# Pair 2 ahead of the table in the opening of a mixed-table FFN kernel

### Which function is being tuned?

```python
def _L0_cond_ref(x, condition, weights):      # x (128, 64, 1024), weights (16, 64, 64)
    W = weights[condition]
    return jnp.einsum('bct,bcd->bdt', x, W)

def _L0_ffn_ref(x, w_q, scale, bias):         # w_q (1024, 1024) int8
    w = w_q.astype(jnp.float16) * scale[None, :]
    out = jnp.einsum('bsi,io->bso', x, w)
    return out + bias

x = x + _L0_ffn_ref(_L0_cond_ref(x, itok_B_0_15, L0_cond_weights), L0_ffn_w_q, L0_ffn_scale, L0_ffn_bias)
```

### What does the change do?

On the load queue the four quarters of x of pair 2 go ahead of the two copies of the table. VectorE turns pair 2 ahead of its scaling of weight block 7, and ScalarE takes its high word ahead of widening block 7. GpSimd makes one of its two copies of the table's high words, waits for the table's low words, takes the low word of pair 2, and then makes the second copy.

```diff
@@ load queue
             for g in GROUPS:
                 load_half(1, g, BACK, s_xq[1])
+            load_quarters(2, 2)
             for b in range(BP):
                 sp.dma_start(table[rows(b), :, :], cond_w).then_inc(s_table, DMA)
             sp.dma_start(cond_sb[:, :], cond.rearrange("(a b) -> a b", a=1)).then_inc(s_cond, DMA)
-            load_quarters(2, 2)
             load_quarters(3, 3)
@@ GpSimd
-            pool.wait_ge(s_table, BP * DMA)
-            for at in (0, 2 * D):
+            def table_high(at):
+                pool.wait_ge(s_table, BP * DMA)
                 nc.gpsimd.tensor_copy(parts[:, :, at:at + D], table[:, :, :]).then_inc(s_thi, 1)
+
+            table_high(0)
+
+            pool.wait_ge(s_tlo, 1)
             take_low(2, THIRD)
+            table_high(2 * D)
             nc.gpsimd.memset(ones[:, :], ONE).then_inc(s_ones, 1)
@@ ScalarE
             widen(5)
             widen(6)
+            take_high(2, THIRD)
             widen(7)
-            take_high(2, THIRD)
@@ VectorE
-            for k in range(5, KT):
-                scale_w(k)
+            scale_w(5)
+            scale_w(6)
             dve.wait_ge(s_xtlo, 1)
             transpose(2, 2, 0, 0)
+            scale_w(7)
             dve.wait_ge(s_table, BP * DMA)
             dve.wait_ge(s_thi, 1)
             nc.vector.tensor_tensor(parts[:, :, D:2 * D], table[:, :, :], parts[:, :, 0:D].bitcast(fp32),
```

### What does the profiler show before the change?

One profiled execution on the slowest core, in us unless ns is written; L12 is line 12 of the kernel. 1 busy time (PEld: TensorE's weight loads), 2 busy tenths in 40 slices (PEclk: granted clock), 3 DMA queues, 4 the chain that ended last, 5 costly groups with the idle time before them and its releaser, 6 DMA issues.

```text
span 534.3 us, 9054 instructions
## 1 busy us (share of the span) xinstructions
PE 528.5 (99%) x2351; PEld 347.0 (65%) x2351; DVE 447.9 (84%) x555; ACT 455.9 (85%) x711; POOL 420.8 (79%) x268
## 2 busy tenths in 40 slices
PE   8999999999999999999999999999999999999997
PEld 4787666666666666666666666666666666666664
DVE  7888888888888888888888889888898888888874
ACT  6799898898888988988988988999989999898661
POOL 3548888787787887787887888899988999878783
PEclk9999999999999999999999999999999999999999
DMA  6987988877877778878779777788788797886756
GB/s 183 246 186 197 219 183 197 198 178 210 207 180 201 180 183 226 180 192 200 173 200 224 170 195 189 182 215 186 184 206 215 197 202 187 213 204 147 191 118 237
DMA packets 58764, 103.94 MB, mean 195 GB/s; under 512 B 6609, under 2 KB 41682, under 8 KB 58738
## 3 DMA queue, kind: packets, MB, share of 16 engines
q1 hardware_dynamic: 49058, 71.13, 42.5%
q0 software_dynamic: 8640, 31.46, 35.2%
q10 hardware_dynamic: 1040, 1.05, 0.6%
HBM read 69.01 MB, written 34.60 MB: 194 GB/s over the span
## 4 chain that ended last, share of the span: by engine, by line
PE 97%; ACTq 1%; ACT 1%; DVE 0%; issue 0%; DVEq 0%; POOL 0%; POOLq 0%
PE g_ps L833 40%; PE g_ps L840 38%; PE o_ps L911 11%; PE g_ps L820 8%; PE g_ps L931 0%; ACTq L543 0%; ACTq L537 0%; PE g_ps L862 0%; DVE gg L689 0%; ACT L548 0%; ACT w L520 0%; POOL xt_lo L421 0%; DVEq L142 0%; ACT gg L515 0%; ACT xt_hi L525 0%
## 5 line engine op out<-in xcount | busy, mean ns | idle before, releaser
L833 PE MATMUL g_ps<-w,xt_hi 128*128 128x512 f32 x928 | 245.5, 407 | 0.0
L840 PE MATMUL g_ps<-w,lo 128*128 128x512 f16 x928 | 211.1, 380 | 0.0
L689 DVE TENSOR_TENSOR gg<-g_ps,gg 64x512 fp32r<-64x512 f32 x248 | 170.8, 689 | 43.3 <-ACT gg L515 36.9
L833 PEld LDWEIGHTS g_ps<-w,xt_hi 128*128 128x128 f32 x928 | 174.6, 188 | 44.1
L515 ACT ACTIVATE gg<-g_ps 64x512 fp32r<-64x512 f32 x248 | 146.0, 589 | 51.8 <-PE g_ps L833 44.4
L380 POOL TENSOR_TENSOR res<-res,bias_bc 128x1024 f32<-128x1024 f32 x60 | 129.5, 2159 | 62.0 <-DVE res L717 61.7
L840 PEld LDWEIGHTS g_ps<-w,lo 128*128 128x128 f16 x928 | 84.1, 98 | 108.7 <-issue 16.0
L717 DVE TENSOR_TENSOR res<-o_ps,low 64x1024 f32<-64x1024 f32 x120 | 146.7, 1222 | 5.0 <-ACT low L532 1.4
L371 POOL TENSOR_TENSOR lo<-xt,xt_hi 128x1024 f16<-128x1024 f32 x58 | 146.0, 2517 | 2.1 <-ACT xt_hi L484 1.8
L532 ACT ACTIVATE low<-o_ps 64x1024 f32<-64x1024 f32 x124 | 125.2, 1010 | 6.1 <-PE o_ps L911 4.6
L683 DVE STREAM_TRANSPOSE xt<-xq 128x1024 f32<-128x1024 f32 x62 | 77.2, 1245 | 24.2 <-POOL xq L387 22.0
(11 more groups left out here) (55 smaller groups left out, 171.1 us busy)
## 6 DMA issues: line engine op xcount, KB each, us to landing
out_dram<-res SPq DMA_DIRECT2D x61, 512.0 KB, 3.2
xq<-in_x_dram SPq DMA_DIRECT2D x240, 128.0 KB, 4.0
res<-in_x_dram POOLq DMA_DIRECT2D x60, 512.0 KB, 5.6
wq_words<-in_x_dram SPq DMA_DIRECT2D x2, 512.0 KB, 6.5
xq<-out_dram SPq DMA_DIRECT2D x8, 128.0 KB, 3.6
res<-in_x_dram SPq DMA_DIRECT2D x2, 512.0 KB, 5.3
xq<-in_x_dram SPq DMA_DIRECT2D x12, 64.0 KB, 2.3
out_dram<-wq_words SPq DMA_DIRECT2D x3, 256.0 KB, 3.8
```

Of the source, the lines that this page charges most:

```text
L689: nc.vector.tensor_tensor(gg[two][b][rows(1 - b), cols(h)], g_ps[two][h][rows(b), :], gg[two][b][rows(b), cols(h)].bitcast(fp32), ALU.subtract
L833: last = nc.tensor.matmul(g_ps[two][h][:, :], xt_hi[two][:, k, :], w[:, k, cols(h)], start=(first and k == 0), stop=(not first and k == KT ...
L840: last = nc.tensor.matmul(g_ps[two][h][:, :], lo16[two][:, k, :], w16[:, k, cols(h)], start=(first and k == 0), stop=(not first and k == K ...
```

### How long did it take before?

| | |
|---|---|
| time, median of 3 | 536.0 us (535.99 to 536.07) |
| the profiled execution | 535.98 us, span 534.3 us |
| PE busy | 528.5 us (99% of the span) |
| VectorE (DVE) busy | 447.9 us (84%) |
| ScalarE (ACT) busy | 455.9 us (85%) |
| GpSimd (POOL) busy | 420.8 us (79%) |
| granted TensorE clock | full speed in all 40 slices |
| share of PE in the chain that ended last | 97% |

### Faster or slower?

The kernel needs nearly the same time, 0.24% more.

The changed kernel takes 537.33 us (median of 13 runs, 537.03 to 537.58) against 535.95 us before (13 runs, 535.93 to 536.1): a ratio of 1.0024, with a 95% interval of 1.0017 to 1.0032. It is slower by 1.38 us. The profiled execution's span grew from 534.3 to 535.9 us, by 1.6 us.

What follows compares the result with a forecast made beforehand. The prediction took TensorE to bound the kernel, also where the change acts; its wait for VectorE's draining stays, so the terms on its path sum to nothing: 536.0 us, with a range of 535.6 to 536.5 us.

Steps and rivals of the forecast that it cites:

- the deadline of the second copy: GpSimd's second table copy was to end near 23.6 us, just ahead of the pick at 23.77 us.
- the table's landing: Table and x of pair 2, equal in bytes, were to swap landings: x at about 15.6 us, table at 17.8 us.
- TensorE's first wait: After its opening products, at about 23.15 us, TensorE was to wait some 0.3 us for VectorE's draining, as before.
- x of pair 2: On VectorE: x was to land at about 15.6 us and be turned from then to 16.9 us.
- Block 7: VectorE was to scale it until 18.05 us, ScalarE to widen it until about 19.1 us; TensorE needs it at 20.3 us.
- The low word of pair 2: On GpSimd, after the table's low words: 2.40 us, ready at 22.6 us, a gain of under 0.1 us.
- The forecast way to a slower end: Table 1.5 us later than taken delays pair 0's draining; TensorE's wait grows about 1.2 us, to 537.2 us.

### Why was the prediction wrong?

The main cause: the change makes GpSimd's second copy of the table's high words end at 24.15 us instead of 17.65 us, and ScalarE's queue waits for that copy ahead of reading the two table numbers of pair 0 into registers. Before, these reads ran from 21.4 us, under ScalarE's draining of pair 0 (21.30 to 23.74 us). Now they run with no work of ScalarE beside them, 1.41 us from 24.19 us to the first pick of pair 0 at 25.60 us (a pick is ScalarE's copy of one batch's matrix out of the table, which TensorE's second product needs). With nothing but one wait, for ScalarE's own draining, put ahead of the reads in the kernel before, the time went from 535.96 to 537.25 us. With the reads moved ahead of the wait for the copy in the changed kernel, it went from 537.33 to 535.97 us.

**The failed step: the deadline of the second copy.** The prediction set the end of that copy (forecast 23.6 us) against the start of the pick (23.77 us) and called it just in time. From that it put the cost on TensorE's path at nothing; it was 1.38 us. The pick is not the first thing behind that wait. Its numbers are read on ScalarE's queue between the wait and the pick, and the timeline of the engine doesn't show such reads. The real deadline was about 1.4 us earlier (23.77 - 1.41 = 22.36 us), and a copy at 23.6 us would have missed it as well: with GpSimd's part of the change alone the copy ended at 23.71 us, ahead of 23.77 us, and the kernel took 537.16 us. The Trainium skill, "Perfetto Trace Analysis", section "Sequencer Loop", says that a sequencer pushes engine instructions into a queue but executes control instructions itself; this trace agrees, since the reads ran at 21.4 us beside a draining that lasted until 23.74 us, and stood still once a wait was not met.

**A size that was off: the table's landing.** The forecast was 17.8 us; the first copy started at 18.32 us in the profile after, and at 17.45 and 17.78 us in two other runs with the same order of loads. The late landing explains little: GpSimd's part alone, with the table at 15.6 us, already cost 1.20 of the 1.38 us. Even with the table that early the second copy ended at 23.71 us, since it sat behind the low word of pair 2 (2.40 us), which had to wait for the table's low words and pair 2's own high word, both ready near 20.15 us.

**How 1.83 us at the pick became the loss.** The prediction had the pick on time and said nothing of what lies behind it. There ScalarE has nearly no slack: before, it ran from 21.30 to 34.23 us without a gap of over 0.03 us, and its first wait was 0.25 us for TensorE, in front of taking down the sums of pair 1:

```profile
33.02 1.21 ACT L515 ACTIVATE gg<-g_ps 64x512 fp32r<-64x512 f32 x2
34.48 2.07 ACT L532 ACTIVATE low<-o_ps 64x1024 f32<-64x1024 f32 x2 [0.25 <-PE o_ps L911]
```

What ScalarE is late by, less that gap, reaches TensorE within 0.04 us:

| kernel | pick starts, late by | ScalarE takes down pair 1, late by | TensorE's second product of pair 3, late by | median |
|---|---|---|---|---|
| before | 23.77 | 34.48 | 45.34 | 535.95 |
| GpSimd's part alone | 25.16, 1.39 | 35.65, 1.17 | 46.51, 1.17 | 537.16 |
| one wait ahead of the reads | 25.27, 1.50 | 35.77, 1.29 | 46.63, 1.29 | 537.25 |
| the whole change | 25.60, 1.83 | 36.10, 1.62 | 46.96, 1.62 | 537.33 |

In the whole change TensorE lost it in parts: 0.82 us at the second product of pair 0 (25.43 to 26.25 us), where it waited for the pick itself; by the second product of pair 2 it was 1.37 us late (38.48 to 39.85 us), since VectorE's sum of pair 1 waited for what ScalarE had taken down; and 1.62 us at that of pair 3. From there on it gave nothing back: the span ended 1.6 us later. The median of the whole change lost 1.38 us, 0.24 us less than the table's 1.62 us, since the profiled execution was the slowest of the 13.

**What held.** TensorE's first wait, about 0.35 us near 23.1 us, stayed: it goes on at 23.48 us before and 23.49 us after. x of pair 2 came ahead of the table and was turned from 15.62 us. Block 7 was widened by 19.07 us and held up nothing. The low word of pair 2, forecast under 0.1 us earlier, came 0.49 us later (ready at 23.17 us, not 22.68 us), as it had to wait for the table's low words; TensorE waited for VectorE until about 23.34 us all the same. All this gained nothing, as forecast: with the loads, the turn and the high word moved but GpSimd's copies left in their old place, the kernel took 536.22 us, a ratio of 1.0004 (0.9995 to 1.0013). The forecast way to a slower end, a late table that pushes VectorE's draining of pair 0, didn't happen: that draining started at 21.93 us in both kernels. That its price, 537.2 us, lay close to the measured time is chance.

### What carries over to other kernels?

Measure the slack of a result that others wait for up to the first instruction behind the wait on the waiting engine's queue, register reads among them, not up to the row in the engine's timeline that uses the result; a long "issue" in front of such a row (1.85 us here) is a reason to look at the queue's own rows. Put reads of numbers that don't depend on the waited-for data ahead of the wait: here they then hid under 2.4 us of other work. And where the bounding engine is fed by one that runs without gaps, expect a delay of that feeder to count in full, less the next gap that it has: so it was in all three slower kernels here.

### What else the runs showed

Two register reads and what goes with them took 1.41 us when nothing covered them (24.19 to 25.60 us): a first load of 0.49 us and a second of 0.28 us, each followed by an operation of about 0.16 us and a short one.

GpSimd and VectorE slowed each other where an operation of VectorE with both inputs in SBUF met one of GpSimd. With both copies ahead of the low word of pair 2 and the rest as changed, VectorE's subtraction of the table's words took 1.96 us instead of 1.18 us, and GpSimd's low word of pair 2 took 3.38 us instead of 2.40 us. VectorE's began at 18.92 us under GpSimd's second copy, which ended at 19.82 us; GpSimd's low word began at 19.77 us and VectorE was done at 20.88 us. Taken as one after the other, that is 19.82 + 1.18 = 21.0 us for VectorE and 20.88 + 2.40 = 23.3 us for GpSimd, against 20.88 and 23.15 us in the trace. The Trainium skill, "SBUF — State Buffer", section "SBUF: two separate sides", says that an operation of VectorE with two SBUF inputs and one of GpSimd that reads SBUF hold a shared port pair in turn; the trace agrees within 0.15 us. It also fits that VectorE's draining, with one input in PSUM, kept its 0.69 us a piece beside GpSimd's low word, and that the turn of pair 3, with one input in all, took 1.24 us beside it in the changed kernel (from 20.61 us) and left it at 2.40 us. In the changed kernel GpSimd's wait for the table's low words keeps the subtraction and the low word apart.
